# The first expert's start in a sorted expert MLP: sums over partitions by a product with ones, squares on ScalarE, weight loads by SyncE, and the second sequence's first products in front

### Which function is being tuned?

```python
Wi_b, Wo_b = Wi[expert_idx], Wo[expert_idx]          # 512 x 2048, 2048 x 512
h = gelu(einsum('bsh,bhi->bsi', x, Wi_b) + bi_b)
o = einsum('bsi,bih->bsh', h, Wo_b) + bo_b
r = o + x
y = (r - mean(r)) * rsqrt(var(r) + 1e-12) * gamma_b + beta_b
e0, e1, e2, e3 = the features of y in fours
out = [e0*ct + e1*st, -e0*st + e1*ct, e2*cp + e3*sp, -e2*sp + e3*cp]
```

### What was edited?

All of it is in the first expert's start. SyncE issues Wo's quarters, between bi and the three small vectors. ScalarE takes the sine first, squares all quarters of Wi and the bias, loads the Gelu table early by a one-column Gelu, and writes all hi parts. The sums over partitions become a product with a matrix of ones on TensorE (`column_sums`, into r_ps), and VectorE works out the scales (`matrix_scale`, `bias_scale`) and writes all lo parts, Wo's after the first sequence's last lo group, which moves ahead of them. VectorE prepares the angles before the tables and writes rot before the scale of Wi. POOL does nothing for the first expert and begins the second when all lo parts are written. TensorE's turn s = 1 takes the four banks of the second sequence's first product in front and then the four second products; SyncE's transposes of the second sequence's h wait for these (s_bg2), as they overwrite what they read.

```diff
@@ SyncE
             load_bi(sp, e0, 0, s_bbias)
-            load_bgb(sp, e0, 0, s_bbias)
+            raw = wo16[:, 1].rearrange("p a k n -> p (a k n)").bitcast(F32)
+            for q in range(Q):
+                sp.dma_start(by_rows(raw[:, q * QN:(q + 1) * QN]), wo_quarter(e0, q)).then_inc(s_braw[Q + q], 16)
+            load_bgb(sp, e0, 0, s_bbgb)
...
                     for n in range(NB - 1):
+                        if not inner and s == 1:
+                            sp.wait_ge(s_bg2, n + 1)
                         transpose_h(n)
@@ POOL (boot_matrix, boot_bias and the split of Wo's last two quarters go)
-            pool.wait_ge(s_braw[0], 16)
-            chain.step(g.tensor_tensor(acc0, first_raw, first_raw, ALU.mult))
-            chain.step(g.tensor_copy(boot_ss[:, 0:1], fold(acc0)))
-            g.engine_nop().then_inc(s_bsqp, 1)
-            boot_matrix(0)
-            boot_bias()
-            boot_matrix(1)
...
-            pool.wait_ge(s_blo, Q + WO_SPLIT)
+            pool.wait_ge(s_blo, 2 * Q)
             g.engine_nop().then_inc(s_wo, 1)
@@ ScalarE
+            def bias_squares():
+                act.wait_ge(s_bbias, 16)
+                for h in range(2):
+                    chain.step(a.activation(drop[:, 0:I // 2], bi_all[:, 0, h * I // 2:(h + 1) * I // 2], ACT.Square,
+                                            accum_out=boot_ss[:, 2 * Q + 1 + h:2 * Q + 2 + h]))
+                a.nop().then_inc(s_bsqb, 1)
+
             def hi_parts(m):
-                act.wait_ge(s_bscale, (1, 3)[m])
-                for q in range((Q, WO_SPLIT)[m]):
+                act.wait_ge(s_bscale, m + 1)
+                for q in range(Q):
...
             load_x(0, 0, slot_value(act, BATCH, 0, S - 1))
+            act.wait_ge(s_ang, 1)
+            a.activation(angle[:, 20:24], angle[:, 16:20], ACT.Sin).then_inc(s_sin, 1)
+            squares(0, 0)
             act.wait_ge(s_tables, 2)
-            e0 = slot_value(act, EXPERT, 0, E - 1)
-            fetch_x(1, 1)
             sum_x(0, 0)
             squares(0, 1)
+            fetch_x(1, 1)
             hi_x(0)
             squares(0, 2)
             squares(0, 3)
+            chain.step(a.activation(spare[:], boot_ss[:, 0:1], ACT.Gelu))
+            bias_squares()
+            hi_parts(0)
             sum_x(1, 1)
-            for q in range(Q):
-                act.dma_start(by_rows(raws[1][:, q * QN:(q + 1) * QN]),
-                              wo_quarter(e0, q)).then_inc(s_braw[Q + q], 16)
-            act.wait_ge(s_ang, 1)
-            a.activation(angle[:, 20:24], angle[:, 16:20], ACT.Sin).then_inc(s_sin, 1)
-            hi_parts(0)
             for q in range(Q):
                 squares(1, q)
             iteration(0, 0)
@@ VectorE
-                if back:
+                if back and (inner or s > 1):
                     lo_group(s - 1, 1 - k, NB - 1)
...
+            def matrix_scale(m):
+                dve.wait_ge(s_bsum, m + 1)
+                total = boot_ss[:, 2 * Q:2 * Q + 1]
+                step(v.reduce_sum(total, r_ps[:, m * Q:(m + 1) * Q], AX.X))
+                exponent(total)
+                v.tensor_scalar(as_int(wscale[:, m:m + 1]), as_int(TM), float(-EXP1), float(SCALE * EXP1),
+                                ALU.mult, ALU.add).then_inc(s_bscale, 1)
...
+            scale_x(0)
+            lo_x(0)
             dve.wait_ge(s_tabp, 2)
             for col, src, sign in ((0, 0, 1), (1, 1, 1), (2, 2, 1), (3, 2, -1), (4, 3, 1), (5, 3, -1)):
                 step(v.tensor_scalar(rot[:, :, col], o_ps[:, 0, src * S:(src + 1) * S], float(sign), None, ALU.mult))
-            total(1)
-            dve.wait_ge(s_bscale, 2)
+            matrix_scale(0)
+            lo_parts(0)
+            v.engine_nop().then_inc(s_wi, 1)
+            bias_scale()
             iteration(0, 0)
+            lo_group(0, 0, NB - 1)
+            matrix_scale(1)
             lo_parts(1)
+            dve.wait_ge(s_bbgb, 48)
@@ TensorE
+            def first_iteration():
+                b, r = slot_value(pe, BUF, 1, 1), slot_value(pe, RANK, 1, E - 1)
+                pe.wait_ge(s_xT, 32)
+                pe.wait_ge(s_wi, r + 1)
+                for n in range(NB):
+                    first_product(1, 1, n, b)
+                for n in range(NB):
+                    pe.wait_ge(s_blo, Q + n + 1)
+                    last = second_product(0, 0, n, 0)
+                    if n < NB - 1:
+                        last.then_inc(s_bg2, 1)
+
+            def column_sums(m):
+                pe.wait_ge(s_bsq, (m + 1) * Q)
+                t.matmul(r_ps[:, m * Q:(m + 1) * Q], ones_m[:], boot_ss[:, m * Q:(m + 1) * Q],
+                         start=True, stop=True).then_inc(s_bsum, 1)
...
             last.then_inc(s_tabp, 1)
+            column_sums(0)
             pe.wait_ge(s_xT, 16)
             first_product_by_quarters()
-            pipeline(pe, iteration)
+            column_sums(1)
+            pipeline(pe, lambda s, k, inner=False: first_iteration() if not inner and s == 1 else iteration(s, k, inner))
```

More of the change, by code:

```diff
@@ L120, in expert_mlp_rotate_kernel @@
         pool_s = sb("pool_s", [P, 4])
-        boot_ss = sb("boot_ss", [P, 2 * Q + 2])
+        boot_ss = sb("boot_ss", [P, 2 * Q + 3])
+        ones_m = sb("ones_m", [P, P])
+        spare = sb("spare", [P, 1])
         z_ps = pb("z_ps", [P, NB, BANK])
@@ L168, in expert_mlp_rotate_kernel @@
         s_bbias = sem("s_bbias")
+        s_bbgb = sem("s_bbgb")
         s_stage = [sem(f"s_stage{i}") for i in range(2)]
@@ L281, in _ @@
                                    BOUND * EXP1)):
-                last = g.memset(consts[:, j:j + 1], c)
-            last.then_inc(s_iota, 1)
+                g.memset(consts[:, j:j + 1], c)
+            g.memset(ones_m[:], 1.0).then_inc(s_iota, 1)
             def scale_of(ss, scale_out, outs, chain):
@@ L303, in scales @@
                     scale_of(ss, None, [(col(NBI), 5)], chain)
[L306 to L324, removed]
             PIECE = 512
@@ L588, in _ @@
             v.tensor_scalar(tab[0:1, BATCH:BATCH + 1], least[:, 1:2], S - 1, None, ALU.bitwise_and).then_inc(s_tables, 1)
+            dve.wait_ge(s_angin, 32)
+            turns, r = angle[:, 4:6], angle[:, 8:10]
+            step(v.tensor_scalar(turns, angle[:, 0:2], 1.0 / 6.283185307179586, TO_INTEGER, ALU.mult, ALU.add))
+            step(v.tensor_scalar(turns, turns, -TO_INTEGER, None, ALU.add))
+            step(v.tensor_copy(r, angle[:, 0:2]))
+            for part in TWO_PI_PARTS:
+                step(v.scalar_tensor_tensor(out=r, in0=turns, scalar=-part, in1=r, op0=ALU.mult, op1=ALU.add))
+            step(v.tensor_scalar(angle[:, 18:20], r, BELOW_PI, -BELOW_PI, ALU.min, ALU.max))
+            step(v.scalar_tensor_tensor(out=r, in0=angle[:, 18:20], scalar=-1.0, in1=angle[:, 18:20],
+                                        op0=ALU.mult, op1=ALU.max))
+            v.tensor_scalar(angle[:, 16:18], r, -1.0, 1.5707963267948966, ALU.mult, ALU.add).then_inc(s_ang, 1)
             pos, start, first, rank, fe = (cols[:, j:j + 1] for j in range(5))
@@ L747, in _, with exponent, bias_scale @@
             los = [w[:, 0, 1].rearrange("p k n -> p (k n)") for w in (wi16, wo16)]
[L749 to L752, removed]
-                step(v.reduce_sum(boot_ss[:, 2 * Q + m:2 * Q + m + 1], boot_ss[:, m * Q:(m + 1) * Q], AX.X))
-                v.engine_nop().then_inc(s_bsum, 1)
+            def exponent(ss):
+                step(v.tensor_scalar(as_int(TM), as_int(ss), 24, None, ALU.logical_shift_right))
+            def matrix_scale(m):
[5 more added lines that the diff above has]
+                                ALU.mult, ALU.add).then_inc(s_bscale, 1)
+                for k, c in (((IWI, INVERSE), (AWI, INVERSE + 30)), ((IWO, INVERSE),))[m]:
+                    step(v.tensor_scalar(as_int(ex[:, 0, k:k + 1]), as_int(TM), float(EXP1), float(c * EXP1),
+                                         ALU.mult, ALU.add))
+            def bias_scale():
+                dve.wait_ge(s_bsqb, 1)
+                total = boot_ss[:, 2 * Q:2 * Q + 1]
+                step(v.reduce_sum(total, boot_ss[:, 2 * Q + 1:2 * Q + 3], AX.X))
+                exponent(total)
+                step(v.tensor_scalar(as_int(ex[:, 0, NBI:NBI + 1]), as_int(TM), float(EXP1), float(BOUND * EXP1),
+                                     ALU.mult, ALU.add))
             def lo_parts(m):
-                for q in range((Q, WO_SPLIT)[m]):
+                dve.wait_ge(s_bscale, m + 1)
+                for q in range(Q):
                     c = slice(q * QN, (q + 1) * QN)
@@ L854, in second_product @@
                     last.then_inc(s_g2, 1)
+                return last
             def iteration(s, k, inner=False):
                 back, here = there(s, -1, inner), there(s, 0, inner)
-                boot = not inner and s == 1
                 b = b1 = r1 = None
                 if back:
-                    b1 = slot_value(pe, BUF, s - 1, 1)
-                    if not boot:
```

(6 more changed lines are left out.)

38 lines of the change are left out of this document (2 added, 36 removed).

### What does the profiler show before the change?

One profiled execution on the slowest core, in us unless ns is written; L12 is line 12 of the kernel. 1 busy time (PEld: TensorE's weight loads), 2 busy tenths in 40 slices (PEclk: granted clock), 3 DMA queues, 4 the chain that ended last, 5 costly groups with the idle time before them and its releaser, 6 DMA issues.

```text
span 2801.4 us, 55611 instructions
## 1 busy us (share of the span) xinstructions
PE 2684.1 (96%) x12306; PEld 1208.4 (43%) x12307; DVE 1956.2 (70%) x4919; ACT 931.1 (33%) x1689; POOL 1369.6 (49%) x1619
## 2 busy tenths in 40 slices
PE   2899999999999999999999999999999999999998
PEld 1344444444444444444444444444444444444443
DVE  4576677667777767777777776777777776777676
ACT  4333333333333333333333333333333333333332
POOL 4778617871007872478600478606873577500000
PEclk9899999999999999999999999999999999999999
DMA  4658556765436665657544658546675658444343
GB/s 159 150 132 195 118 136 148 182 144 122 86 82 167 173 148 126 147 130 186 139 98 88 147 131 180 141 98 157 159 162 132 165 131 168 113 91 89 82 97 65
DMA packets 742561, 375.90 MB, mean 134 GB/s; under 512 B 682816, under 2 KB 682944, under 8 KB 733824
## 3 DMA queue, kind: packets, MB, share of 16 engines
q1 hardware_dynamic: 677568, 173.95, 34.9%
q0 software_dynamic: 25984, 130.29, 14.7%
q10 hardware_dynamic: 38976, 71.32, 7.8%
HBM read 174.13 MB, written 33.55 MB: 74 GB/s over the span
## 4 chain that ended last, share of the span: by engine, by line
PE 78%; DMA 6%; DVE 6%; issue 5%; DVEq 2%; POOL 2%; ACT 1%; ACTq 0%; SPq 0%; POOLq 0%
PE z_ps L834 39%; PE o_ps L850 39%; DMA xT<-x 3%; DMA hT<-h 2%; DVE z_ps L647 1%; DVEq L196 1%; DMA xbuf<-in_x 1%; ACT z_ps L472 1%; DVE h L657 0%; ACT x L467 0%; DVE y L702 0%; POOL wo L340 0%; ACTq L196 0%; DVE ln L674 0%; DVE r_ps L673 0%
## 5 line engine op out<-in xcount | busy, mean ns | idle before, releaser
L834 PE MATMUL z_ps<-wi,xT 128*128 x6096 | 1407.2, 381 | 45.0 <-issue 21.7
L850 PE MATMUL o_ps<-wo,hT 128*128 x6144 | 1415.7, 380 | 17.2 <-DMA hT<-h 9.2
L834 PEld LDWEIGHTS z_ps<-wi,xT 128*128 128x128 f16 x6096 | 598.0, 98 | 781.4 <-issue 89.0
L850 PEld LDWEIGHTS o_ps<-wo,hT 128*128 128x128 f16 x6144 | 602.6, 98 | 748.4 <-issue 29.0
L472 ACT ACTIVATE z_ps<-z_ps 128x512 f32<-128x512 f32 x512 | 299.3, 585 | 1777.7 <-DVE z_ps L647 1763.4
L647 DVE SCALAR_TENSOR_TENSOR z_ps<-z_ps,tok,bi_all 128x512 f32<-128x512 f32 x512 | 387.5, 757 | 203.6 <-PE z_ps L834 144.5
L406 POOL TENSOR_TENSOR wi<-staged 128x512 f32<-128x512 f32 x112 | 117.1, 1046 | 658.3 <-DVE r_ps L667 647.2
L657 DVE SCALAR_TENSOR_TENSOR h<-z_ps,tok,h 128x512 f16<-128x512 f32 x512 | 380.6, 743 | 2.5 <-ACT h L478 1.6
L478 ACT ACTIVATE h<-z_ps,tok 128x512 f16<-128x512 f32 x512 | 352.4, 688 | 21.9 <-DMA hT<-h 0.4
L652 DVE SCALAR_TENSOR_TENSOR x<-xbuf,tok,x 128x512 f16<-128x512 f16 (+1 forms) x128 | 115.7, 904 | 192.2 <-ACT x L467 192.2
L702 DVE SCALAR_TENSOR_TENSOR y<-r_ps,rot,y 128x128 f32<-128x128 f32 x512 | 194.5, 455 | 5.8 <-ACT y L485 2.6
(11 more groups left out here) (126 smaller groups left out, 1407.8 us busy)
## 6 DMA issues: line engine op xcount, KB each, us to landing
staged<-in_L_cond_Wi POOLq DMA_DIRECT2D x56, 1024.0 KB, 5.9
staged<-in_L_cond_Wo POOLq DMA_DIRECT2D x56, 1024.0 KB, 6.7
xbuf<-in_x ACTq DMA_DIRECT2D x128, 256.0 KB, 3.6
out<-y ACTq DMA_DIRECT2D x128, 256.0 KB, 3.4
hT<-h SPq DMA_TRANSPOSE x512, 3.9
bi_all<-in_L_cond_bi POOLq DMA_DIRECT2D x7, 1024.0 KB, 9.4
wi<-in_L_cond_Wi SPq DMA_DIRECT2D x4, 1024.0 KB, 8.5
wo<-in_L_cond_Wo ACTq DMA_DIRECT2D x4, 1024.0 KB, 11.5
```

The lines of the kernel that those rows point to most:

```text
L834: last = t.matmul(z_ps[:, n, :], xT16[:, j, a, k, :], wi16[:, bass.ds(b, 1), w, k, cs], start=(k == 0 and (a, w) == PASSES[0]), stop=(k == ...
L850: last = t.matmul(o_ps[:, j, :], hT16[:, n, a, c, :], wo16[:, bass.ds(b, 1), w, n * GC + c, :], start=(n == 0 and c == 0 and (a, w) == PAS ...
```

### How fast was the old version?

| | us |
|---|---|
| median of 3 runs | 2804.8 (2800.49 to 2823.32) |
| the profiled execution | 2803.09 |
| its span, first to last instruction | 2801.4 |
| TensorE products busy | 2684.1 (96%) |
| VectorE busy | 1956.2 (70%) |
| POOL busy | 1369.6 (49%) |
| ScalarE busy | 931.1 (33%) |

### Faster or slower?

Run time went down by 0.58%.

| | us |
|---|---|
| before, median of 20 runs | 2806.44 |
| after, median of 20 runs | 2790.04 (2776.49 to 2823.95) |
| after / before | 0.9942, 95% interval 0.9927 to 0.9957 |
| the profiled execution: before, after | 2803.09, 2784.27 |

The longest run of after, 2823.95, had a lower granted clock (0.987) than the other 19 and is left out of the ratio. The change gains 0.58%, 16 us of 2806 (12 to 20): inside the range, and under the one per cent that the text put as the bound for "faster". But 2790 is 10 us above the forecast of 2780, although the start itself came out better than forecast. Of the 10, 3.3 are the base: the forecast was taken from 2803.1, and the median of 20 runs is 2806.4. So the first question is where the rest went.

The account below looks back on a forecast made before the run. TensorE's steady run of products was taken as bounding and unchanged, so only its start counts: 84.7 instead of 108.18, 23.5 us less. 2803.1 - 23.5 = 2779.6, stated as 2780 us, range 2769 to 2793.

Parts of the forecast that it names:

- The first rival: First x's transpose isn't held up by Wo's loads: first z bank at 44.8, total 2776 us; chance 0.2.
- the last: Path not shortened: VectorE's two extra quarters and the late transpose meet an unseen cost, 2792 us; chance 0.05.
- The start: TensorE's unbroken run, from the third sequence's first bank, begins at 84.7 instead of 108.18, 23.5 us less.
- the twelve products behind the idle time: Third sequence's first twelve products on TensorE, after idling 4.6 us, cost 1.85 us more than the usual 2.6.
- the lo parts at 2.28 each: VectorE's lo parts of Wi and Wo were taken at 2.78 us each, with POOL idle.
- a first z bank 1.9 later: First sequence's first z bank was forecast at 48.2 where it was 64.64, 16.4 us gained.
- From there on nothing waits for the boot: After the third sequence's first bank, 108.18 in the kernel before, TensorE's run depends on nothing from the first expert's start.
- I count nothing: POOL begins the second expert at 73.4 instead of 105.44; no later product waits for POOL, so 0 us.
- The phase rival: Second expert's 16 loads, begun 6.7 us earlier against TensorE, delay transposes of h: up to 54 us, 2834; chance 0.03.
- one of the prediction's signs of being wrong: TensorE's idle time after 100 us clearly above the 41 us of before.
- Its reason against itself: Later experts' loads follow a POOL wait for VectorE (647 us in 6 waits), so they keep their phase.
- the second rival: The third x lands in the second expert's loads: 5 us more, 2785, or all of it, 2790; chance 0.12.

Follow-up runs that it names:

- experiment 1: The changed kernel with SyncE issuing Wo's quarters and the three small loads after the first x's transpose: ratio 0.9946 to before, median 2789.62 us.
- experiment 7: The changed kernel with four 512-column multiplications on POOL while VectorE writes Wi's lo parts: one run, 2786.71 us.
- experiment 2: The changed kernel with POOL starting the second expert only after the first sequence's last second product: ratio 0.9961 to before, median 2792.74 us.
- Experiments 4: The changed kernel with the partition sum for Wi's scale back on POOL, squares staying on ScalarE: ratio 0.9923 to before, median 2783.08 us.
- experiment 5: The changed kernel with Wi's partition sum back on POOL and a one-column POOL copy just ahead of it: one run, 2795.21 us.

### Why was the prediction right, and where it was off?

*The mechanism of the start.* POOL off the path, the transpose behind Wo on SyncE's queue, VectorE's lo parts of Wo setting the end, the third x releasing the run: each is in the rows. The transpose was put at 37.8 and landed at 38.50. The first rival, that it overtakes, is refuted (experiment 1). So is the last, that the path isn't shortened.

*Its terms.* The start was put at 84.7 and came at 82.38. From the end of Wo's lo parts (71.6 forecast, 71.5 measured) to the z bank it took 2.2 us instead of 4.03: -1.9 at the z bank, 73.74 for 75.6. From there to the third sequence 8.6 instead of 7.2, since the third x landed in 4.65 beside POOL's loads and not in about 3: +1.4. And the twelve products behind the idle time, 2.19 us and not 4.6, kept the full clock (granted 1.00) and took 2.76: -1.85. Together -2.35. Two more terms were mis-sized and cancelled inside: the lo parts at 2.28 each instead of 2.78 (the row they came from had POOL at work beside VectorE, experiment 7), and a first z bank 1.9 later (50.09 for 48.2), since the products began 0.75 later and the 48 products took 13.37 where 4.56 + 3 x 2.6 = 12.4 had been taken.

*The step that failed* is "From there on nothing waits for the boot", with POOL's "I count nothing": the steady part was taken as unchanged. It gave back 7.0 us in the profile and 9 by the medians, and one of the prediction's signs of being wrong came true: TensorE's idle time from 104 us to the end is 59.8 us, and 52.6 in before, counted to the end as well. The phase rival named the kind of loss, longer waits for transposes of h (15.0 us for 9.2), but looked for it in the second expert's loads, and experiment 2 moved these without any gain. Its reason against itself doesn't hold either: the six waits of POOL stand at line 406, behind the first two loads of an expert, which POOL issues when its last split is done. In after two of these start at 1790.20, 5.4 us ahead of the bank before the wait at 1802.56; in before they start 10.4 ahead of the same bank. So these loads did not keep their phase. Whether that, the code loads or something else makes the h late, no run isolates: the cause of what was given back stays open. That the median, 2790, is the figure of the second rival is chance: that rival's late landing cost 1.5 us here.

*A right sum for a wrong reason.* The diff replaces POOL's sum over partitions by a product with ones, and the text booked 15 us of POOL's issue to it. Experiments 4 and 5 show that the sum costs 0.40 and that the issue is POOL's change of work, which costs the path nothing where POOL is idle. For the scale of Wi, taking the squares and the steps behind the sum away from POOL would have been enough; the product isn't what saves.

### What carries over to other kernels?

Read what an "issue" gap stands between, and not which instruction comes after it: on POOL it may be the price of a change of work, and it leaves the path when POOL has time for the change before the work is due. A load that is moved to a queue moves everything issued behind it, so put the small transpose that the first product needs ahead of the megabytes. And when a start is shortened in a kernel with a long steady part, measure the steady part for itself, at a landmark: a gain of 25 us at the start and one of 16 in the total are two results.

### What did the runs show of the hardware that was not expected?

- A partition all-reduce on POOL has a price on either side, at every change between it and tensor operations. The kernel after still has 14 of them, for the later experts; this is their line (28 MODIFY_POOL_CONFIG, the idle time ahead of the 14, and that of the tensor operation behind them, in us):

```profile
L385 POOLq MODIFY_POOL_CONFIG  x28: 4/11/16, 124.8 to 2346.5; - x28
...
  issue: 82.6, 14
...
  POOL pool_s L294: 101.0, 14
```

That is 5.9 us ahead and 7.2 behind in the mean (7.09 and 8.12 in before's first, 9.94 ahead in experiment 5); with an idle POOL ahead, 23 us in experiment 4, nothing of it is seen. The Trainium skill ("GPSIMD Engine Reference", section "Instruction dispatch") has about 6 us for the first call to a freshly loaded kernel; the traces agree, and show it at every change and on the way back too.
- POOL's code comes in loads of 8 KB about every 128 instructions, and where one met the fourth expert's bias load, x's transpose landed after 15.7 to 21.1 us in six kernels of seven, against 10.7 to 12.9 without it. Why a load of 8 KB does that, no run shows.
- Issuing a DMA can itself take 8.39 us: SyncE stood at the third quarter of Wo, with the four quarters of Wi, bi and two quarters of Wo issued just ahead of it. In experiment 1, where the four quarters of Wo followed more than ten microseconds after Wi's, their issue took 2.77 in all.
